# Attention products and differences on VectorE alone, with angles and scores in PSUM and fp32 directions and output projection

### What does this kernel compute?

```python
# x: (2, 2048, 512); 16 query heads, 8 key/value heads, D = 32, E = 16
def _softmax_kernel(x, R):
    n = jnp.sqrt(jnp.sum(x * x, axis=-1, keepdims=True))
    x = x / jnp.maximum(n, 1e-06)
    p = jnp.einsum('...d,ed->...e', x, R)
    return jnp.concatenate([jnp.sin(p), jnp.cos(p)], axis=-1) / math.sqrt(F)
q, k, v = ...                                # projections with biases, split into heads
q = q * cos + _rotate_half(q) * sin          # k likewise; k and v repeated to 16 heads
qp, kp = _softmax_kernel(q, rand_matrix), _softmax_kernel(k, rand_matrix)
kv = jnp.einsum('bhsf,bhsd->bsfd', kp, v)    # summed over heads, per token
out = jnp.einsum('bhsf,bsfd->bhsd', qp, kv).reshape(b, s, HID) @ Wo.T + bo
x = _layernorm(x + out)
# feed-forward, 512 -> 4096 -> 512, weights as 4-bit codes with a scale per 32
gate, up = x @ Wg.T, x @ Wu.T
x = _layernorm(x + (gelu_tanh(gate) * up) @ Wd.T)
```

### Which lines change?

All differences and all 16 products are computed on VectorE. Query angles and raw scores stay in PSUM; the scaling of the scores by ScalarE is dropped, its shift going into the product and its factor into the residual addition. The directions and the output projection are single fp32 products, so the low halves of rotated jobs, directions, attention output and Wo go, with the fp16 copies on ScalarE. The bias of the output projection is added to the rows by GpSimd. PSUM banks and the order of the steps change: unit 0 is loaded and decoded ahead of the rotation, the second half of the projection weights is prepared after it, and the dummy products that kept TensorE busy ahead of the second directions are dropped.

```diff
+SCORE_SCALE = -2.0 * GROUP / D
+SCORE_SHIFT = GROUP * E / D / SCORE_SCALE
...
-        feat = (bank[0:2], bank[7:8])
-        row_bank = bank[4:8]
-        gate, up, down = bank[0:2], bank[2:4], bank[4:8]
+        feat = (bank[4:6], bank[7:8])
+        score_bank = bank[3]
+        row_bank = bank[0:2] + bank[6:8]
+        gate, up, down = bank[4:6], bank[2:4], row_bank
...
+            def rows_bias(rt):        # GpSimd
...
+                nc.gpsimd.tensor_tensor(rows[:, rt, :], rows[:, rt, :], bo, ALU.add).then_inc(rows_biased, 1)
...
-            def rescore(u):
...
-            def turned_high(rt):
+            def turned(rt):
                 act.wait_ge(sum_ready, rt + 1)
                 ge(act, att_ready, rt - 1)
...
+                nc.scalar.activation(ot[:, rt % 2, :], row_bank[rt], ACT.Copy).then_inc(ot_ready, 1)
...
+            def product(n):           # VectorE
+
+                rt, tt = divmod(n, TT)
+                dve.wait_ge(dif_used, rt // 2 * TT + tt + 1)
+                dve.wait_ge(value_used, tt // 2 + 1)
+                to, scores, values = product_operands(n)
+                nc.vector.scalar_tensor_tensor(to, scores, SCORE_SHIFT, values, ALU.add, ALU.mult).then_inc(prod_ready, 1)
...
                 for s in JOBS_OF[half]:
                     at = (tt % per_bank) * width + (s - JOBS_OF[half].start) * 4 * E
                     for c in range(2):
-                        for a, b in HALVES:
-                            last = nc.tensor.matmul(feat[half][tt // per_bank][:, at:at + 4 * E],
-                                                    ring[:, s, a, c, tt * P:(tt + 1) * P], r16[:, b, c, :],
-                                                    start=(c == 0 and a + b == 0), stop=(c == 1 and a == 1))
+                        last = nc.tensor.matmul(feat[half][tt // per_bank][:, at:at + 4 * E],
+                                                ring32[s][:, c * TB + tt * P:c * TB + (tt + 1) * P],
+                                                rdir[:, c * 4 * E:(c + 1) * 4 * E], start=c == 0, stop=c == 1)
...
                 for kt in range(KT):
-                    for a, h in HALVES:
-                        nc.tensor.matmul(row_bank[rt], ot[:, rt % 2, a, kt, :], wo[:, h, kt, :],
-                                         start=(kt == 0 and a + h == 0), stop=False)
...
+                    last = nc.tensor.matmul(row_bank[rt], ot[:, rt % 2, kt * P:(kt + 1) * P], wo[:, kt, :],
+                                            start=kt == 0, stop=kt == KT - 1)
...
+                if t == 0:
+                    pe.wait_ge(dif_ready, UNITS)
+                if t == 1:
+                    ge(pe, prod_ready, products_by(False, 4 * TT))
...
+POOL_ORDER = [("rows_bias", 0), ("rows_bias", 1), ("rows_bias", 2), ("rows_bias", 3)]
+
+SCALAR_ORDER = ([("prepared", 0), ("narrow", 0), ("whi", 0), ("square", 0), ("square", 1), ("square", 2), ("square", 3)] +
+                [("root", 0)] + [("weights_high", k) for k in range(KT)] +
+                [("sine", 0), ("sine", 1), ("sine", 2), ("sine", 3),
+                 ("square", 4), ("square", 5), ("narrow", 1), ("root", 1), ("whi", 1), ("narrow", 2), ("sine", 4),
+                 ("turned", 0), ("sine", 5),
+                 ("sine", 6), ("sine", 7), ("turned", 1),
+                 ("keep_high", 0), ("keep_high", 1), ("whi", 2), ("narrow", 3),
+                 ("whi", 3), ("narrow", 4), ("turned", 2), ("whi", 4), ("narrow", 5), ("turned", 3)])
...
+VECTOR_ORDER = ([("weights_low_0", k) for k in range(KT)] + [("prepare", 0), ("dq", 0), ("wlo", 0)] +
+                [("rotate", k) for k in range(4)] + [("weights_low_1", k) for k in range(KT)] +
+                [("norm_inverse", 0), ("norm", 0), ("dif", 0), ("dif", 1), ("norm", 1), ("dif", 2), ("value", 0), ("value", 1),
+                 ("scores", 0), ("dif", 3), ("product", 0), ("scores", 1), ("product", 1), ("scores", 2), ("product", 2),
+                 ("scores", 3), ("product", 3), ("product", 4), ("rotate", 4), ("rotate", 5), ("product", 5), ("product", 6),
+                 ("product", 7), ("norm_inverse", 1),
+                 ("norm", 2), ("dif", 4), ("dif", 5), ("dif", 6), ("dif", 7), ("dq", 1), ("scores", 4), ("product", 8),
+                 ("scores", 5), ("product", 9), ("wlo", 1), ("scores", 6), ("product", 10), ("scores", 7),
+                 ("product", 11), ("product", 12), ("product", 13), ("product", 14), ("product", 15),
+                 ("add", 0), ("add", 1), ("ln", 0), ("dq", 2), ("keep_low", 0), ("keep_low", 1),
+                 ("wlo", 2), ("dq", 3), ("wlo", 3), ("dq", 4), ("wlo", 4), ("dq", 5)])
...
-TENSOR_ORDER = ([("warm", 0), ("heads", 0), ("norms", 0), ("values", 0)] + [("directions", n) for n in range(TT)] +
-                [("heads", 1), ("values", 1), ("norms", 1), ("keep_warm", 13)] +
+TENSOR_ORDER = ([("warm", 0), ("heads", 0), ("norms", 0)] + [("directions", n) for n in range(TT)] +
+                [("values", 0), ("values", 1), ("heads", 1), ("norms", 1)] +
                 [("directions", n) for n in range(TT, 2 * TT)] +
                 [("sum", 0), ("sum", 1), ("project_o", 0), ("project_o", 1), ("sum", 2), ("turn_x1", 0), ("turn_x1", 1),
                  ("sum", 3), ("project_o", 2)])
```

More of the change, by code:

```diff
@@ L55 @@
 W_SCALE = 256.0
-R_SCALE = 64.0
-O_SCALE = 64.0
-BO_SCALE = 128.0
 X1_SCALE = 1024.0
@@ L72 @@
 WARM_UPS = 10
+PAIRS = HALF_HEADS * KV_HEADS
+SCORE_SCALE = -2.0 * GROUP / D
+SCORE_SHIFT = GROUP * E / D / SCORE_SCALE
 C_IDENT = 0
@@ L155, in build @@
         XT = sb("x_transposed", 2 * KT * TB, F16)
-        WO = sb("wo_halves", 2 * KT * HID, F16)
+        WO = sb("wo_rows", KT * HID)
         XROWS = sb("rows", TT * HID)
         TAB = sb("rotary_table", 2 * TB)
-        ANG = sb("angles", TT * NORM_HEADS * E)
+        ANG = sb("angles", 512 + TT * KV_HEADS * E)
         V = sb("values", TT * KVW)
-        OT = sb("o_transposed", 2 * 2 * KT * P, F16)
+        OT = sb("o_transposed", 2 * KT * P)
         CODES = sb("code_ring", 2 * UC, I32)
@@ L187, in build @@
         xs = carve(ZA, 8 * PART, KT * TB).rearrange("p (k n) -> p k n", k=KT)
[L188 to L193, removed]
+        ring32 = [carve(ZB, 8 * TB * k, 2 * TB) for k in range(QK_JOBS)]
         squares = carve(ZB, QK_JOBS * 8 * TB, QK_JOBS * TB).rearrange("p (s n) -> p s n", s=QK_JOBS)
@@ L204, in build @@
         xt = XT[:, :].rearrange("p (h k n) -> p h k n", h=2, k=KT)
-        wo = WO[:, :].rearrange("p (h k n) -> p h k n", h=2, k=KT)
+        wo = WO[:, :].rearrange("p (k n) -> p k n", k=KT)
         rows = XROWS[:, :].rearrange("p (t n) -> p t n", t=TT)
         tab = TAB[:, :].rearrange("p (c n) -> p c n", c=2)
-        first_angles = TT * FIRST_HEADS * E
-        ang = [ANG[:, 0:first_angles].rearrange("p (t n) -> p t n", t=TT),
-               ANG[:, first_angles:].rearrange("p (t n) -> p t n", t=TT)]
+        key_angles = ANG[:, 512:].rearrange("p (t n) -> p t n", t=TT)
+        warm = carve(V, 0, TB, F16)
         val = V[:, :].rearrange("p (t n) -> p t n", t=TT)
-        ot = OT[:, :].rearrange("p (b s k n) -> p b s k n", b=2, s=2, k=KT)
-        r16 = R16[:, :].rearrange("p (h c n) -> p h c n", h=2, c=2)
+        ot = OT[:, :].rearrange("p (b n) -> p b n", b=2)
         def head_slice(half):
@@ L268, in build @@
         sum_ready = sem("sum_ready")
-        ot_hi, ot_lo = sem("ot_hi"), sem("ot_lo")
+        ot_ready = sem("ot_ready")
         att_ready, x1_ready, tr_ready = sem("att_ready"), sem("x1_ready"), sem("tr_ready")
@@ L285, in ge, with raw_score @@
                 eng.wait_ge(semaphore, value)
[L287 to L293, removed]
+        def raw_score(u):
+            if u in POOL_UNITS:
+                return score[:, u, :]
+            at = DVE_UNITS.index(u)
+            return score_bank[:, at * PAIRS:(at + 1) * PAIRS]
@@ L295, in products, with product_operands @@
+        def product_operands(n):
             rt, tt = divmod(n, TT)
             half, quarter = divmod(rt, 2)
-            eng.wait_ge(score_ready, half * TT + tt + 1)
-            eng.wait_ge(value_used, tt // 2 + 1)
             shape = [P, HALF_HEADS // 2, KV_HEADS, D]
[L300 to L327, removed]
+            heads = slice(quarter * (HALF_HEADS // 2), (quarter + 1) * (HALF_HEADS // 2))
+            return (prod[half][:, heads, :, tt, :],
+                    raw_score(half * TT + tt).rearrange("p (h g) -> p h g", g=KV_HEADS)[:, heads, :].unsqueeze(3)
+                    .to_broadcast(shape),
+                    val[:, tt, :].rearrange("p (g d) -> p g d", d=D).unsqueeze(1).to_broadcast(shape))
@@ L329, in products_by @@
         def products_by(pool, below):
             order = [n for step, n in (POOL_ORDER if pool else VECTOR_ORDER) if step == "product"]
-            return max(i + 1 for i, n in enumerate(order) if n < below)
+            return max((i + 1 for i, n in enumerate(order) if n < below), default=0)
         @block.sync
@@ L345, in _ @@
```

(145 more changed lines are left out.)

48 lines of the change are left out of this document (10 added, 38 removed).

### What did one profiled run look like?

One profiled execution on the slowest core, in us unless ns is written; L12 is line 12 of the kernel. 1 busy time (PEld: TensorE's weight loads), 2 busy tenths in 40 slices (PEclk: granted clock), 3 DMA queues, 4 the chain that ended last, 5 costly groups with the idle time before them and its releaser, 6 DMA issues.

```text
span 393.7 us, 5530 instructions; the slowest of 8 cores (389.6 to 393.7 us)
## 1 busy us (share of the span) xinstructions
PE 350.4 (89%) x2007; PEld 201.4 (51%) x2007; DVE 343.1 (87%) x670; ACT 183.1 (47%) x282; POOL 56.4 (14%) x29
## 2 busy tenths in 40 slices
PE   6999856976898699999999999999999999896980
PEld 2476556926875376444444444444444444464740
DVE  1598999999958789899999999999999999996377
ACT  3595944421333345654454446545544555454220
POOL 2242988882000000000000000000000000000000
PEclk9979869889699999999999999999999999998996
DMA  7950000231122023242233333331423233310002
GB/s 192 251 199 2 1 2 0 82 106 53 55 64 71 1 79 109 75 139 87 74 111 105 108 107 106 110 107 57 125 92 104 107 107 108 107 27 2 0 2 107
DMA packets 17546, 32.86 MB, mean 83 GB/s; under 512 B 1904, under 2 KB 2288, under 8 KB 17392
## 3 DMA queue, kind: packets, MB, share of 16 engines
q1 hardware_dynamic: 17520, 32.52, 26.3%
HBM read 31.46 MB, written 1.05 MB: 83 GB/s over the span
## 4 chain that ended last, share of the span: by engine, by line
PE 62%; DVE 28%; issue 5%; ACT 4%; DMA 1%; DVEq 0%; SPq 0%; ACTq 0%
PE bank L871 36%; PE bank L881 16%; PE bank L784 3%; DVE zone_a L302 3%; PE bank L840 2%; DVE weights L699 2%; DVE misc L587 2%; DVE zone_d L316 2%; PE bank L796 1%; DMA zone_a<-wqkv 1%; DVE zone_a L710 1%; DVE misc L618 1%; DVE fp_bits L687 1%; DVE fp_sign L685 1%; DVE zone_c L743 1%
## 5 line engine op out<-in xcount | busy, mean ns | idle before, releaser
L871 PE MATMUL bank<-x_transposed,zone_a 128*128 128x512 f16 (+1 forms) x384 | 66.7, 332 | 5.5 <-DVE zone_c L747 5.4
L871 PE MATMUL bank<-x_transposed,weights 128*128 128x256 f16 (+1 forms) x384 | 65.0, 326 | 5.3 <-DVE zone_c L747 3.5
L486 ACT ACTIVATE zone_d<-zone_c 128x512 f16<-128x512 f32 (+1 forms) x40 | 21.8, 545 | 83.4 <-DVE zone_c L747 83.4
L699 DVE SCALAR_TENSOR_TENSOR weights<-fp_bits,scale_ring 128x1024 f32<-128x1024 fp8e5 x48 | 58.4, 1218 | 0.2
L871 PEld LDWEIGHTS bank<-x_transposed,zone_a 128*128 128x128 f16 x384 | 38.2, 100 | 33.6 <-DVE zone_a L710 4.3
L871 PEld LDWEIGHTS bank<-x_transposed,weights 128*128 128x128 f16 x384 | 37.2, 98 | 32.6 <-issue 6.9
L871 PE MATMUL bank<-x_transposed,zone_b 128*128 128x512 f16 x192 | 42.7, 379 | 0.0
L736 DVE SCALAR_TENSOR_TENSOR zone_c<-zone_c,bank 128x512 f32<-128x512 f32 (+1 forms) x40 | 23.1, 578 | 12.8 <-ACT zone_c L473 12.7
L881 PE MATMUL bank<-zone_a,zone_d 128*128 128x512 f16 x144 | 33.5, 379 | 0.8 <-DVE zone_d L716 0.8
L881 PE MATMUL bank<-weights,zone_d 128*128 128x512 f16 x144 | 33.7, 379 | 0.0
L871 PEld LDWEIGHTS bank<-x_transposed,zone_b 128*128 128x128 f16 x192 | 18.8, 98 | 22.7
(11 more groups left out here) (100 smaller groups left out, 522.7 us busy)
## 6 DMA issues: line engine op xcount, KB each, us to landing
code_ring<-codes SPq DMA_DIRECT2D x48, 256.0 KB, 3.0
scale_ring<-scales SPq DMA_DIRECT2D x48, 256.0 KB, 2.7
zone_a<-wqkv SPq DMA_DIRECT2D x8, 256.0 KB, 8.6
zone_a<-xblk SPq DMA_DIRECT2D x4, 256.0 KB, 6.9
rows<-wo SPq DMA_DIRECT2D x1, 1024.0 KB, 13.4
rows<-x_rows SPq DMA_DIRECT2D x1, 1024.0 KB, 6.8
out<-rows SPq DMA_DIRECT2D x4, 256.0 KB, 2.2
rotary_table<-table SPq DMA_DIRECT2D x1, 512.0 KB, 9.4
```

Source lines behind the costliest of these rows:

```text
L486: nc.scalar.activation(inter[:, nt, 0, lo:hi], inter32[:, t % 2, lo:hi], ACT.Copy).then_inc(inter_hi, 1)
L699: nc.vector.scalar_tensor_tensor(by_nibble(two(W32, u, UW)), by_nibble(two(BITS, u, UW).bitcast(F8)), FP4_BITS * FFN_SCALE, two(SCL, u, UC ...
L871: last = nc.tensor.matmul(ps[:, lo:hi], hidden_weight(c, m, kt, a, nt), xt[:, h, kt, lo:hi], start=(kt == 0 and a + h == 0), stop=(kt == K ...
```

### How long did it take before?

| quantity | value |
|---|---|
| median of 3 runs | 396.68 us (395.14 to 398.71) |
| profiled execution, its own time | 395.53 us |
| its span, slowest core | 393.7 us |
| PE busy | 350.4 us (89%) |
| DVE busy | 343.1 us (87%) |
| ACT busy | 183.1 us (47%) |
| POOL busy | 56.4 us (14%) |

### Faster or slower?

New time over old: 1.0083, so slower.

The changed kernel takes 400.03 us against 396.53 us for the kernel before: the ratio is 1.0083, with a 95% interval of 1.0062 to 1.0104, so it is slower by about 3.3 us. The profiled execution took 399.46 us, its slowest core 397.7 us. The prediction was 388 us with a range of 381 to 394, so the time lies above the range, and less than 1% above the kernel before.

What follows compares the result with a forecast made beforehand. VectorE was taken to bound the kernel up to the feed-forward part. About 11 us less VectorE work, against 3 us of delay, puts the feed-forward part about 8 us earlier: 388 us, range 381 to 394.

Steps and rivals of the forecast that it cites:

- Less work on VectorE: Ahead of the feed-forward part, VectorE's net work falls by about 11 us, after 19.5 us of added differences and products.
- The directions in fp32: On TensorE, the four head sums start later behind the fp32 directions, so TensorE comes close to binding; no size given.
- ScalarE's list: On ScalarE, only making unit 0's high half ahead of the first squares was counted, within 3 us of delay.
- The early decode of unit 0: Unit 0 decoded, and its high half made by ScalarE, ahead of the first squares: 3 us of delay.
- The way to the other side: Ahead of the first feed-forward product, late fourth head sum and fp32 output projection on TensorE take whole gain: 402 us.
- the last low half no longer holds VectorE until the fourth sum: On VectorE ahead of the feed-forward part, the last low half no longer waits for the fourth head sum; helps, no size.
- The rest unchanged: Apart from the feed-forward part coming about 8 us earlier, the rest of the kernel keeps its time.

### Why was the prediction wrong?

The change made the kernel 3.3 us slower (a ratio of 1.0083; medians 400.03 and 396.53 us) because the directions as fp32 products hold up VectorE, by 8.6 us, and because ScalarE's new list holds the fifth sine behind the decode of weight unit 1, by 3.7 us. With the directions alone put into one fp16 pass, the low halves of jobs and directions left out, the kernel took 390.5 us; with ScalarE's high half of unit 1 moved behind the seventh sine alone, 395.6 us; with both 385.3 us, a ratio of 0.9732 to the kernel before. The forecast was 388 us.

- **Less work on VectorE: right.** The prediction had it fall by about 11 us, through less contention with GpSimd and dropped low halves, against the work that moved over. VectorE's busy time fell by 9.2 us, from 343.1 to 333.9 us, all of it ahead of the feed-forward part (from 102.1 to 92.8 us): differences from 3.38 to 1.22 us each, products from 2.42 to 1.22 us, and the decode instruction that had averaged 1.09 us to 0.22 us. The trace of the kernel before shows the contention: a product on VectorE and an instruction on GpSimd both started at 48.71 us; the product took 1.22 us and the other 3.20 us, and VectorE's next instruction, begun at 49.84 us beside it, took 3.15 us. The Trainium skill, "SBUF — State Buffer", section "SBUF: two separate sides", has GpSimd and a VectorE instruction with two SBUF inputs share one pair of ports as a lock that the first to start holds for the whole instruction; the trace agrees. Differences and products now also read one input from PSUM; how much of their gain that alone would give was not tried.
- **The directions in fp32: the main step that failed.** They stood in the sum only as something that the head sums "start later" behind; no term was given to them. The six fp16 products of a job and tile became two fp32 ones, and the two groups went from 3.24 to 13.89 us and from 2.72 to 7.06 us; VectorE waited 2.5 and 3.4 us for them and 3.6 us for the values queued behind them. With fp16 directions these waits were gone from the trace. The trace before held the price: the head sums (the sums over the key heads) are fp32 products too, of 128 columns, and one sum of 32 products took 9.15 us, so the 48 directions would be 13.7 us by that row (an estimate), against the 6.0 us that they took as fp16. That is too low against the 20.95 us measured, but far from nothing. Narrower output did not make them cheap.
- **ScalarE's list: overlooked.** The prediction gave ScalarE no term but the high half of unit 0. But ScalarE waits in its list's order: the high half of unit 1 stood ahead of the fifth sine, and needs a decode that VectorE does only after the last difference. ScalarE stood 23.0 us there with the sine table not yet loaded, and VectorE then waited 5.1 us for the sine. With the step moved, those 5.1 us shrank to two waits of 0.5 us.
- **The early decode of unit 0, put at 3 us of delay: about half of that, and it did not reach the directions.** The rotation on VectorE, which starts right behind the low half of unit 0, began at 21.96 us instead of 20.50 us on the profiled cores (21.7 to 22.7 against 18.6 to 20.8 us on all). The first directions still started earlier, at 27.46 us against 30.49 us, since neither the low halves of the jobs nor the products for the values stood ahead of them any more.
- **The way to the other side: the right engine, the wrong place.** The prediction's 402 us came from the fourth head sum and the fp32 output projection. The fourth sum took 8.13 us, before 9.34 us; an output projection took 3.60 us at its quickest, before 2.75 us plus 0.60 us for the bias. With directions and ScalarE's order mended and both of these left in, the kernel took 385.3 us, so they cost little. That the last low half no longer holds VectorE until the fourth sum helped, as forecast: its wait of 2.8 us there is gone. This is in part why VectorE adds the attention to the rows 7.2 us later than before (101.00 against 93.84 us), but starts the feed-forward part only 2.8 us later.
- **The rest unchanged: right.** From 140 to 384 us TensorE was busy 236.93 us, before 236.97 us; what was lost came ahead of the feed-forward part, whose first step on VectorE moved from 122.56 to 125.39 us. With both losses undone it came at 111.05 us.

The lower clock is a part of the price of the directions, and not the whole. The form alone: the second directions ran at a granted clock of 0.50, the 1.2 GHz level, in both kernels, and grew from 2.72 to 7.06 us; and the first ones, at 0.50 with fp16 too, took 1.87 us in one fp16 pass instead of 13.89 us. The clock: in the kernel before it was 0.91 in the first directions. With dummy products ahead of the second directions two of the eight cores ran these at 1.00, the 2.4 GHz level; there they took 3.70 us instead of 7.06 us, and VectorE did not wait for them. On the other six cores the clock fell back to 0.50 within them, and the kernel gained 1.3 us. By the same row the first directions would take 7.4 us at 1.00 (an estimate: 64 records of 116 ns), instead of 13.89 us; what the kernel would gain by that was not shown.

### What carries over to other kernels?

When work goes from a busy engine to a cheaper-looking form on another, price the new form by a row of the same type in the trace, per instruction: here a third of the instructions, in fp32, took 2.6 times as long at the same clock. Look at the clock at which the new form will run, too. When an engine's fixed list is reordered, check for every step that waits on another engine what stands behind it in the list; a step that nobody needs soon must not stand ahead of one that the bottleneck waits for. A part that failed to bring its gain is worth separating before it is dropped: here two neighbouring entries of a list accounted for 3.7 us, more than the whole loss.

### What did the runs show of the hardware that was not expected?

- An fp32 product appears as two records, and up to 128 columns its time hardly depended on the columns: at a granted clock of 1.00 a record took 3.70 / 32 = 116 ns in the directions (64 columns, core 2 of the kernel with dummy products) and 7.31 / 64 = 114 ns in a head sum (128 columns), but 3.60 / 8 = 450 ns in an output projection (512 columns). So a narrow fp32 product is dear against fp16: at 512 columns and a clock of 1.00 a product took 900 ns against 2.75 / 12 = 229 ns in the kernel before, 3.9 times; at 64 columns and 0.50 it took 434 ns against 1.87 / 32 = 58 ns, 7.4 times. Loading fp32 weights of 128x128 took 192 ns in the sums, fp16 weights 98 ns, both at 1.00. The Trainium skill, "TensorE: Matmul & The Clock Gate", section "Weight-path perf modes — Fast Weight Load (FWL) and DoubleRow", says that the fast load is on for 128 weights of a type other than FP32; these two rows agree with it. That the load is what sets the time of a narrow product was not shown.
- The granted clock stayed at 0.50, the 1.2 GHz level, through all of the first directions, during which TensorE never paused. It fell to 0.50 again within the second directions on six cores on which dummy products had raised it and a pause of about 3 us followed (0.56 to 0.69 on average there), and stayed at 1.00 on the two cores on which they followed without a pause. In the fp32 head sums right behind the second directions of the changed kernel it rose to 0.88 on average, and to 1.00 later. What tells these apart was not tried.
- GpSimd's four additions of the bias (5.85 us from 26.87 us on) made four low halves of projection weights on VectorE take 5.68 us, where before they took 2.62 us. In the changed kernel VectorE had to wait 2.5 us for TensorE soon after, which hides most of it. With both losses undone no such wait was left, and the four low halves took 6.15 to 6.48 us on four cores and 2.48 us on the other four, though the additions began within 2 us of them on all; what decides between the two was not looked into.
